# A decoder with routed experts on one core: the first two tile plans in a shorter chain of operations, and the padding rows written later

## The chip, the cores and the metric

One Trainium2 chip, one core of it. The metric is the time of one execution on the device in microseconds (us), taken as the median of several runs. TensorE (PE) multiplies matrices, VectorE (DVE) and ScalarE (ACT) work elementwise, GpSimd (POOL) works elementwise and issues indirect DMAs, and SyncE (SP) issues direct DMAs. Each engine runs its own instructions strictly in order and waits on semaphores.

## The reference, cut to what matters

Input x is 8 sequences of 256 tokens of width 128, all float32. There are three residual blocks:

```python
x = x + attention(layernorm(x), ...)          # 16 heads of 64, causal, gated
x = x + retention(layernorm(x), ctx, ctx)     # 16 heads of 8, decay masks
x = x + ffn(layernorm(x), ...)                # 12 experts of 128 -> 512 -> 128

def ffn(x, Wg, Wup, bup, Wdown, bdown):
    gate_logits = einsum('bsd,de->bse', x, Wg)
    topw, sel = top_k(gate_logits, 3)
    topw = softmax(topw)
    cw = einsum('bsk,bske->bse', topw, one_hot(sel, 12))
    h = gelu(einsum('bsd,edh->ebsh', x, Wup) + bup, approximate=False)
    y = einsum('ebsh,ehd->ebsd', h, Wdown) + bdown
    return einsum('bse,ebsd->bsd', cw, y)
```

The kernel computes only the three chosen experts of each token: 2048 tokens make 6144 rows, which are sorted by expert.

## The kernel before, in words

**Batches and steps.** One batch is one sequence (B = 8). A batch passes attention in 8 steps, one for each pair of heads; `step(cur, prev, nxt, older, s, ...)` is step `s` of batch `cur`. In the same step the engines also do pieces of the retention block and the routing of the batch before it. Batches 1 to 6 run in a hardware loop; the last batch (7) is written out. In one step DVE does `ratio` (`rr`, `rg`: the softmax denominators times the gate, which PE then transposes), `maxima` (`nmx`, which ACT's exponentials wait for), and pieces of the previous batch: `first_residual` in step 3, `read_state` in 4 and 5 (`prod`, which POOL sums up), `second_residual` in step 6 (`x2b`, then `xc`, which PE's `ffn_in` waits for).

**Routing.** DVE counts how many rows each expert has so far (`filled`), and POOL's `send` writes each token three times with an indirect DMA into the DRAM table `tokens_by_expert`, in which each expert has a region of its own of 2304 rows.

**Plans.** The experts' work is cut into tiles: 24 of 256 rows (numbers 0 to 23) and 11 of 128. A plan is a small integer table with the first row and the expert of each tile. It is made on DVE, with the same work on all partitions. `first_plan` has tiles 0 to 6 and is made in the last batch's steps 2, 3 and 5 by `early_plan`; `next_plan` has tiles 7 to 9 (`later_plan`); `plan` has tiles 10 to 23 and is made once all counts are final; `small_plan` has the rest. A link (`link(...)`) between two DVE operations is a semaphore wait for the one before.

**Padding.** The last tile of an expert reads past its rows, and these rows must hold a row number that the results' indirect DMA skips. Before the first plan is used, SP writes 768 padding rows (`PAD`) behind each expert's count as it stands after batch 5: `v_pad` is raised by DVE in step 2, SP's loop reads the row from `pad_row` and issues one DMA for each of 12 experts. POOL's `begin(B - 2)` waits until they have landed (`padded`), since its rows overwrite padding.

**SP's queue** has one order written out: the context loads, the padding loop, `load(0)` to `load(6)`, `load(7)` to `load(9)`, then `load(10)` and on. `load(n)` reads the plan and fetches tile n's rows into `xg`, one of six buffers. `load(7)` also waits until batch 6 has been sent, `load(10)` until batch 7 has.

**The tiles on PE** run as `turn_tokens(n + 1)` (two transposes of `xg`, which wait for that load), `up(n)`, `down(n - 1)`. `turn_tokens(0)` lies inside the last attention step. DVE's `tokens(n)` and `results(n)` and POOL's `scatter(n)` go with them; from tile 2 on a scatter is also held until PE has done the up product of a tile 3 or 4 further on.

Of the kernel before, what the change touches and what calls it, by code (L numbers as in the profile page):

```python
# [37 lines left out]
TILES = BIG + SMALL  # L38
DEPTH = 6
CAP = N + SLOTS  # L40
PAD = 2 * S + SLOTS
ROWS = E * CAP + SLOTS
ROW = D + 2
SKIP = 1 << 20
# [35 lines left out]
def bc(ap, dim, n):  # L80

    shape = list(ap.shape)
    return ap.unsqueeze(dim).broadcast_to(shape[:dim] + [n] + shape[dim:])


def decoder(nc, x, ctx, norm_w, wq, wkv, wout, wg, f_wg, f_wup, f_bup, f_wdown, f_bdown, tables, out):
    with ExitStack() as stack:
        def sb(name, shape, dt=F32):
            return stack.enter_context(nc.sbuf_tensor(name, shape, dt))
# [94 lines left out]
        slot_i = sb("slot_i", [P, T, TOPK], I32)  # L184
        result_row = sb("result_row", [P, T, TOPK], I32)
        packed = sb("packed", [P, T, TOPK, ROW])
        padding = sb("padding", [P, PAD // P, ROW])
        count = sb("count", [P, E])
        steps256 = sb("steps256", [P, N // SLOTS])
        steps128 = sb("steps128", [P, N // P])  # L190
# [18 lines left out]
        whole = sb("whole", [P, E])  # L209
        begun = sb("begun", [P, E])  # L210
        ahead = sb("ahead", [P, E])
        used = sb("used", [P, E])
        base = sb("base", [P, E + 1])
        jump = sb("jump", [P, E])
        first_plan = sb("first_plan", [P, 2, EARLY], I32)
# [43 lines left out]
        def halves(n):  # L259

            return HALVES if n < BIG else 1
# [106 lines left out]
        def _(sp):  # L368
# [22 lines left out]
            def load(n):  # L391
                u = n % DEPTH
                table, k = place_of(n)
                if n >= DEPTH:

                    sp.wait_ge(f_row, n - DEPTH + 1)
                if n >= DEPTH and plain(n - DEPTH):
                    sp.wait_ge(f_T, n - DEPTH + 1)
                r = sp.value_load(table[0:1, 0, k:k + 1], min_val=0, max_val=E * CAP)
                if n == 0:  # L400

                    sp.wait_ge(pe_Z, B * PAIRS)
                    sp.wait_ge(dispatched, (1 + (B - 2) * T * TOPK) * 16)
                if n == EARLY:

                    sp.wait_ge(dispatched, (1 + (B - 1) * T * TOPK) * 16)
                if n == NEXT:

                    sp.wait_ge(dispatched, (1 + B * T * TOPK) * 16)
                sp.dma_start(xg[:, u, 0:halves(n), :], xs[bass.ds(r, halves(n) * P), :].rearrange("(a p) w -> p a w", p=P)).then_inc(ld_e[u], 16)  # L410

            sp.wait_ge(v_pad, 1)
            with sp.Fori(0, E) as i:
                r = sp.value_load(pad_row[0:1, bass.ds(i, 1)], min_val=0, max_val=E * CAP - PAD)
                sp.dma_start(xs[bass.ds(r, PAD), :].rearrange("(a p) w -> p a w", p=P), padding[:, :, :]).then_inc(padded, 16)
            sp.wait_ge(v_first, 1)
            for n in range(EARLY):
                load(n)
            sp.wait_ge(v_next, 1)
            for n in range(EARLY, NEXT):  # L420
                load(n)
            sp.wait_ge(v_plan, 1)
            for n in range(NEXT, TILES):
                if n == BIG - 1:
# [28 lines left out]
        def _(pool):  # L453
# [30 lines left out]
            pool.iota(result_row[:, :, :], [[TOPK, T], [1, TOPK]], base=0, channel_multiplier=NT * TOPK).then_inc(tables_ready, 1)  # L484
            pool.memset(padding[:, :, 0:D], 0.0)
            pool.memset(padding[:, :, D + 1:ROW], 0.0).then_inc(tables_ready, 1)
            pool.iota(padding[:, :, D:D + 1].bitcast(I32), [[0, PAD // P], [0, 1]], base=SKIP, channel_multiplier=0).then_inc(tables_ready, 1)

            pool.affine_select(out=upto[:, :, :], in_=upto[:, :, :], compare_op=ALU.is_ge, fill=0.0, base=0,
                               pattern=[[1, E], [-1, E]], channel_multiplier=0).then_inc(tables_ready, 1)  # L490

            pool.wait_ge(tables_ready, 7)
            pool.dma_start(xs[E * CAP:ROWS, :].rearrange("(a p) w -> p a w", p=P), padding[:, 0:SLOTS // P, :]).then_inc(dispatched, 16)
            pool.memset(spare_p[:, :], 0.0)
            pool.wait_ge(ld_tab, 16)
            pool.wait_ge(v_split, 7)
# [85 lines left out]
                    in_=packed[:, t, k, :], in_offset=None).then_inc(dispatched, 16)  # L582

            def begin(b):
                if b == B - 2:
                    pool.wait_ge(padded, E * 16)
                pool.wait_ge(v_slot, at(b, 1, 1))
                pool.wait_ge(p_pack, at(b, 1, 1))
                carry(1)
# [627 lines left out]
        def _(dve):  # L1217
# [299 lines left out]
            for n, part in enumerate((FIRST, SECOND)):  # L1517
# [4 lines left out]
                if n == 0:  # L1522
                    x_low(0)
            dve.wait_ge(tables_ready, 8)
            dve.tensor_copy(filled[:, :], region[:, :]).then_inc(v_filled, 1)
            step(0, None, None, None, 0, chain())
            dve.wait_ge(a_wqk, 5)
# [38 lines left out]
            def early_plan(part, link):  # L1566
                if part == 0:
                    link(dve.scalar_tensor_tensor(count[:, :], filled[:, :], float(1 - SLOTS), region[:, :], ALU.add, ALU.subtract))
                    link(dve.tensor_tensor(more[:, :, :], bc(count[:, :], 2, M), bc(steps256[:, :], 1, E), ALU.is_gt))
                    link(dve.tensor_reduce(whole[:, :], more[:, :, :], AX.X, ALU.add))  # L1570
                if part == 1:
                    tile_ends(link, whole[:, :])
                    link(dve.tensor_tensor(ahead[:, :], ends[:, :], whole[:, :], ALU.subtract))
                    link(dve.tensor_scalar(ahead[:, :], ahead[:, :], -1.0, float(EARLY), ALU.mult, ALU.add))
                    link(dve.scalar_tensor_tensor(used[:, :], ahead[:, :], 0.0, whole[:, :], ALU.max, ALU.min))
                if part == 2:
                    first_rows(link, whole[:, :], SLOTS)
                    experts_past(link, EARLY)
                    tile_rows(link, EARLY, first_plan, SLOTS).then_inc(v_first, 1)

            def later_plan(part, link):

                if part == 0:
                    link(dve.scalar_tensor_tensor(count[:, :], filled[:, :], float(1 - SLOTS), region[:, :], ALU.add, ALU.subtract))
                    link(dve.tensor_tensor(more[:, :, :], bc(count[:, :], 2, M), bc(steps256[:, :], 1, E), ALU.is_gt))
                    link(dve.tensor_reduce(whole[:, :], more[:, :, :], AX.X, ALU.add))
                    link(dve.tensor_tensor(tiles_of[:, :], whole[:, :], used[:, :], ALU.subtract))
                    dve.tensor_tensor(parts[:, 1, :], filled[:, :], region[:, :], ALU.subtract)
                if part == 1:
                    tile_ends(link, tiles_of[:, :])  # L1590
                    first_rows(link, whole[:, :], SLOTS)
                if part == 2:
                    experts_past(link, NEXT - EARLY)
                    tile_rows(link, NEXT - EARLY, next_plan, SLOTS).then_inc(v_next, 1)
                if part == 3:
                    take(link, NEXT - EARLY)

# [103 lines left out]
            for s in range(2, PAIRS):  # L1701
                if s == 2:
                    dve.wait_ge(v_filled, B - 1)
                    dve.tensor_tensor(parts[:, 0, :], filled[:, :], region[:, :], ALU.subtract)
                    dve.tensor_copy(pad_row[:, :], filled[:, :]).then_inc(v_pad, 1)
                step(b, b - 1, None, None, s, link)
                if s in (2, 3, 5):
                    early_plan((2, 3, 5).index(s), link)
            for s in range(2):
                step(None, b, None, b - 1, s, link)  # L1710
            later_plan(0, link)

            first_residual(b, link)
# [19 lines left out]
            results(1)  # L1733
            route_b(b, link)
            route_c(b, link)
            later_plan(3, link)
            tokens(4)
            results(2)
# [49 lines left out]
```

## Time and profile before

| | us |
|---|---|
| median of 3 runs | 482.97 |
| lowest and highest run | 482.22, 483.41 |
| profiled execution, its time | 482.51 |
| profiled execution, its span in the trace | 480.7 |
| PE busy | 446.0 |
| DVE busy | 368.3 |
| ACT busy | 335.8 |
| POOL busy | 248.0 |

The span is what the trace covers; the time of the same execution is 1.8 us longer. Busy times are sums over the span, and a stage in which PE waits is to be looked for by time: the last batch's attention steps lie at about 300 to 342 us, the tiles from there to 460, and the rest adds up the results.

### The profile page before, as it was taken

What the parts mean: (1) busy time and instruction counts of PE and PEld (TensorE: products, weight loads), DVE (VectorE), ACT (ScalarE), POOL (GpSimd) and SP (SyncE); (2) the same over time, 40 slices, a digit from 0 to 9 for tenths busy, and PEclk for the clock granted to TensorE, in tenths of its full rate; (3) what the DMA queues carried; (4) which work ended last, traced back from release to release, by engine and by line L of the source; (5) the groups of instructions that cost most, each with busy time, mean ns of one, the idle gap of its engine ahead of it and who ended that gap; (6) DMA issues with size and microseconds to landing.
All of it is one profiled execution on the core that took longest, in us unless ns stands there. A gap on an engine that the chain in (4) does not pass through costs nothing.

```text
span 480.7 us, 12479 instructions
## 1 busy us (share of the span) xinstructions
PE 446.0 (93%) x3664; PEld 375.5 (78%) x3664; DVE 368.3 (77%) x1239; ACT 335.8 (70%) x1041; POOL 248.0 (52%) x368
## 2 busy tenths in 40 slices
PE   6899999999999999999999999896887999999980
PEld 6677878787887887778788788664666999999980
DVE  3776678897898888889789888978687766865657
ACT  3899877876877878687697787554355777676650
POOL 5220033558268376645826836664383656576650
PEclk9999999999999999999999999986998999999995
DMA  8990000000000000000000000995101132222237
GB/s 261 370 290 15 1 2 2 0 28 11 6 16 22 6 11 22 11 0 28 11 6 16 17 11 4 201 187 100 46 24 49 57 102 79 68 77 67 57 107 250
DMA packets 38278, 31.69 MB, mean 66 GB/s; under 512 B 3699, under 2 KB 33831, under 8 KB 38240
## 3 DMA queue, kind: packets, MB, share of 16 engines
q1 hardware_dynamic: 34336, 24.22, 19.4%
q0 software_dynamic: 3472, 6.49, 4.3%
q10 hardware_dynamic: 432, 0.53, 0.3%
q8 instruction: 17, 0.28, 0.2%
q14 instruction: 21, 0.17, 0.1%
HBM read 18.91 MB, written 13.04 MB: 66 GB/s over the span
## 4 chain that ended last, share of the span: by engine, by line
PE 61%; DVE 11%; POOL 10%; issue 9%; ACT 5%; DMA 3%; DVEq 0%; POOLq 0%; ACTq 0%; SPq 0%
PE zb L891 7%; PE ob L962 6%; PE zb L1180 5%; PE sc L933 5%; PE xb L1036 5%; PE ob L1180 5%; PE xb L1011 3%; PE tb_a L946 3%; POOL kv L544 3%; PE tb_b L946 2%; POOL tokens_by_expert L580 2%; PE sc L891 2%; PE sc L1150 2%; DMA p_sb<-results_by_token 2%; PE tb_a L891 2%
## 5 line engine op out<-in xcount | busy, mean ns | idle before, releaser
L647 POOL DMA_INDIRECT results_by_token<-y_sb,row_i x59 | 58.7, 994 | 36.3 <-DVE y_sb L1696 15.8
L717 ACT ACTIVATE qk<-zb 128x512 f32<-128x512 f32 x64 | 38.1, 595 | 48.9 <-PE zb L891 48.2
L724 ACT ACTIVATE p_sb<-sc,nmx 128x128 f32<-128x128 f32 x128 | 47.6, 372 | 20.5 <-DVE nmx L1299 20.0
L726 ACT ACTIVATE p_sb<-sc,nmx 128x256 f32<-128x256 f32 x128 | 61.7, 482 | 0.0
L567 POOL TENSOR_TENSOR spare_p<-tri 128x1 f32<-128x1 f32 x36 | 7.3, 203 | 104.2 <-DVE xn L1383 68.1
L962 PE MATMUL ob<-pT,v_sb 128*64 128x256 f32 (+1 forms) x512 | 57.7, 348 | 1.0 <-DVE oT L1317 1.0
L933 PE MATMUL sc<-qk 64*128 64x256 f32 (+1 forms) x512 | 57.7, 343 | 0.5 <-ACT qk L717 0.5
L580 POOL DMA_INDIRECT tokens_by_expert<-packed,slot_i x48 | 47.7, 995 | 8.9 <-issue 7.1
L933 PEld LDWEIGHTS sc<-qk 64*128 64x128 f32 x512 | 45.2, 190 | 3.6 <-ACT qk L717 0.6
L962 PEld LDWEIGHTS ob<-pT,v_sb 128*64 128x64 f32 x512 | 32.0, 140 | 20.3 <-issue 9.5
L1317 DVE TENSOR_TENSOR oT<-ob,pT 128x256 f32<-128x256 f32 x64 | 26.9, 421 | 23.1 <-PE ob L962 22.4
L1299 DVE TENSOR_REDUCE nmx<-sc 128x2 f32<-128x512 f32 x64 | 43.4, 678 | 0.0
L733 ACT ACTIVATE pT<-tb_a 128x512 f32<-128x512 f32 x64 | 39.4, 616 | 2.7 <-PE tb_b L951 2.7
L733 ACT ACTIVATE pT<-tb_b 128x512 f32<-128x512 f32 x64 | 39.9, 624 | 0.0
L1312 DVE TENSOR_TENSOR rg<-rr,gate 128x256 f32<-128x256 f32 x64 | 35.4, 554 | 2.2
L891 PE MATMUL zb<-xT_hi,wqk_hi 128*128 128x256 f32 x112 | 35.8, 320 | 0.0
L946 PE MATMUL tb_a<-ident,p_sb 128*128 128x128 f32 x192 | 32.3, 277 | 0.2
L824 ACT ACTIVATE hT<-sc,bup_sb 128x256 f32<-128x256 f32 (+1 forms) x72 | 26.0, 439 | 8.9 <-PE sc L1150 5.8
L1180 PE MATMUL zb<-wdn_all,hT 128*128 x248 | 30.7, 275 | 1.4 <-ACT hT L824 1.4
L946 PE MATMUL tb_b<-ident,p_sb 128*128 128x128 f32 x192 | 31.8, 275 | 0.0
L891 PE MATMUL zb<-xT_hi,wqk_lo 128*128 128x256 f32 x112 | 31.5, 281 | 0.0
L891 PE MATMUL zb<-xT_lo,wqk_hi 128*128 128x256 f32 x112 | 31.3, 279 | 0.0
(316 smaller groups left out, 1309.8 us busy)
## 6 DMA issues: line engine op xcount, KB each, us to landing
tokens_by_expert<-padding SPq DMA_DIRECT2D x12, 390.0 KB
xg<-tokens_by_expert SPq DMA_DIRECT2D x24, 130.0 KB, 2.3
wup_all<-in_L_ffn_Wup SPq DMA_DIRECT2D x1, 3072.0 KB, 15.2
wdn_all<-in_L_ffn_Wdown SPq DMA_DIRECT2D x12, 256.0 KB, 4.9
wkv_sb<-in_L_attn_Wkv SPq DMA_DIRECT2D x2, 512.0 KB, 6.5
ctx_b<-in_ctx SPq DMA_DIRECT2D x8, 128.0 KB, 2.1
results_by_token<-y_sb,row_i POOLq DMA_INDIRECT x59
x_all<-in_x SPq DMA_DIRECT2D x1, 896.0 KB, 10.3
```

The costliest lines, as they stand in the source:

```text
L580: pool.indirect_dma_start(out=xs, out_offset=bass.IndirectOffsetOnAxis(ap=slot_i[:, t, k:k + 1], axis=0), in_=packed[:, t, k, :], in_offse ...
L647: pool.indirect_dma_start(out=ys, out_offset=bass.IndirectOffsetOnAxis(ap=row_i[:, u, a:a + 1], axis=0), in_=y_sb[:, u, a, :], in_offset=None,
L717: act.activation(qk[:, :, :].rearrange("p h j -> p (h j)"), zb[:, :], ACT.Copy).then_inc(a_qk, 1)
L724: act.activation(p_sb[:, w, h, 0:P], sc[:, k, S:S + P], ACT.Exp, bias=nmx[:, w, 0, n:n + 1], accum_out=total[:, w, 0, h:h + 1])
L726: act.activation(p_sb[:, w, h, P:3 * P], sc[:, k, 0:S], ACT.Exp, bias=nmx[:, w, 1, n:n + 1], accum_out=total[:, w, 1, h:h + 1]).then_inc(a ...
L733: ins = act.activation(pT[:, s % 2, h, :], tb[h][:, :], ACT.Copy)
L891: ins = pe.matmul(o, lhs[l], rhs[m], start=(n == 0), stop=(last and n == 2), skip_group_check=True)
L933: ins = pe.matmul(sc[:, score_bank(w, h), o:o + n], qk[r, 0, t * P:(t + 1) * P], qk[r, 1, 0:n], start=False, stop=(t == 0), skip_group_che ...
L946: pe.transpose(tb[h][:, k * P:(k + 1) * P], p_sb[:, s % 2, h, k * P:(k + 1) * P], ident[:, :])
L962: ins = pe.matmul(ob[h * DH:(h + 1) * DH, t * P:S], v_sb[:, t, 2 * s + h, :], pT[:, s % 2, h, t * S:(2 + t) * P], start=(t == 0), stop=(t ...
L1180: ins = pe.matmul(ffn_out(n)[:, a * D:(a + 1) * D], hT[:, n % 2, k, a * P:(a + 1) * P], wdn_all[:, bass.ds(e, 1), k, :].rearrange("p a d - ...
L1299: dve.tensor_reduce(nmx[:, w, 1, :], sc[:, w:w + 2, 0:S], AX.X, ALU.max, negate=True).then_inc(v_nm, 1)
```

## The change: what it does, and the diff

It has three parts. (1) The arithmetic of the first two plans is rewritten: the jump from one expert's region to the next is made from the number of whole tiles alone, and a row is a sum of steps with the tile's own 256 rows as a thirteenth term; the last operation is one conversion of both rows of the table. Operations that only later plans need (`ahead`, `used`) move behind step 1 of the last pipeline turn. `early_plan` is now dealt over steps 2, 3, 4 and 5. (2) The padding shrinks from 768 rows an expert to 128. (3) The padding is written behind the final counts: `v_pad` is raised after the last batch's routing, and SP's padding loop stands between `load(9)` and `load(10)`; `load(10)` waits for it, and POOL's `begin(B - 2)` no longer does.

```diff
-PAD = 2 * S + SLOTS
+PAD = P
...
         def load(n):
...
                 if n == NEXT:
 
                     sp.wait_ge(dispatched, (1 + B * T * TOPK) * 16)
+                    sp.wait_ge(padded, E * 16)
...
-            sp.wait_ge(v_pad, 1)
-            with sp.Fori(0, E) as i:
-                r = sp.value_load(pad_row[0:1, bass.ds(i, 1)], min_val=0, max_val=E * CAP - PAD)
-                sp.dma_start(xs[bass.ds(r, PAD), :].rearrange("(a p) w -> p a w", p=P), padding[:, :, :]).then_inc(padded, 16)
             sp.wait_ge(v_first, 1)
             for n in range(EARLY):
                 load(n)
             sp.wait_ge(v_next, 1)
             for n in range(EARLY, NEXT):
                 load(n)
+            sp.wait_ge(v_pad, 1)
+            with sp.Fori(0, E) as i:
+                r = sp.value_load(pad_row[0:1, bass.ds(i, 1)], min_val=0, max_val=E * CAP - PAD)
+                sp.dma_start(xs[bass.ds(r, PAD), :], padding[:, 0, :]).then_inc(padded, 16)
             sp.wait_ge(v_plan, 1)
             for n in range(NEXT, TILES):
...
             def begin(b):
-                if b == B - 2:
-                    pool.wait_ge(padded, E * 16)
                 pool.wait_ge(v_slot, at(b, 1, 1))
...
             dve.wait_ge(tables_ready, 8)
+            dve.tensor_scalar(steps_on[:, :, E], tau[:, 0:EARLY], float(SLOTS), None, ALU.mult)
+            dve.memset(used_all[:, E:E + 1], 0.0)
+            dve.memset(capped[:, :, 1], float(E * CAP))
...
                 if part == 1:
+                    dve.tensor_scalar(jump[:, :], whole[:, :], float(-SLOTS), float(CAP), ALU.mult, ALU.add)
                     tile_ends(link, whole[:, :])
-                    link(dve.tensor_tensor(ahead[:, :], ends[:, :], whole[:, :], ALU.subtract))
-                    link(dve.tensor_scalar(ahead[:, :], ahead[:, :], -1.0, float(EARLY), ALU.mult, ALU.add))
+                if part == 2:
+                    first_tiles(link, EARLY, first_plan)
+                if part == 3:
+                    last_rows(link, EARLY, first_plan).then_inc(v_first, 1)
+                if part == 4:
+                    link(dve.scalar_tensor_tensor(ahead[:, :], whole[:, :], float(EARLY), ends[:, :], ALU.add, ALU.subtract))
                     link(dve.scalar_tensor_tensor(used[:, :], ahead[:, :], 0.0, whole[:, :], ALU.max, ALU.min))
-                if part == 2:
-                    first_rows(link, whole[:, :], SLOTS)
-                    experts_past(link, EARLY)
-                    tile_rows(link, EARLY, first_plan, SLOTS).then_inc(v_first, 1)
+
+            def first_tiles(link, n, table):
+
+                link(dve.tensor_tensor(past[:, 0:n, :], bc(ends[:, :], 1, n), bc(tau[:, 0:n], 2, E), ALU.is_le))
+                link(dve.tensor_tensor(steps_on[:, 0:n, 0:E], past[:, 0:n, :], bc(jump[:, :], 1, n), ALU.mult))
+                dve.tensor_reduce(tiles_f[:, 1, 0:n], past[:, 0:n, 0:E - 1], AX.X, ALU.add)
+
+            def last_rows(link, n, table):
+
+                link(dve.tensor_reduce(capped[:, 0:n, 0], steps_on[:, 0:n, :], AX.X, ALU.add))
+                link(dve.tensor_reduce(tiles_f[:, 0, 0:n], capped[:, 0:n, :], AX.X, ALU.min))
+                return dve.tensor_copy(table[:, :, :], tiles_f[:, :, 0:n])
...
                 if s == 2:
                     dve.wait_ge(v_filled, B - 1)
                     dve.tensor_tensor(parts[:, 0, :], filled[:, :], region[:, :], ALU.subtract)
-                    dve.tensor_copy(pad_row[:, :], filled[:, :]).then_inc(v_pad, 1)
                 step(b, b - 1, None, None, s, link)
-                if s in (2, 3, 5):
-                    early_plan((2, 3, 5).index(s), link)
+                if s in (2, 3, 4, 5):
+                    early_plan(s - 2, link)
             for s in range(2):
                 step(None, b, None, b - 1, s, link)
+            early_plan(4, link)
             later_plan(0, link)
...
             route_b(b, link)
             route_c(b, link)
+            dve.tensor_copy(pad_row[:, :], filled[:, :]).then_inc(v_pad, 1)
             later_plan(3, link)
```

`later_plan` (tiles 7 to 9) is rewritten in the same way: its last part has 6 operations instead of 7, its middle part 6 instead of 5.

On DVE, at the end of the last batch's step 5 (after the last `prod`), the kernel before has the whole end of the first plan:

```order
L1365 TENSOR_TENSOR prod<-xb,qt 128x512 [waits p_ret,pe_RET]
L1549 TENSOR_TENSOR begun<-whole,ends 128x12
L1550 SCALAR_TENSOR_TENSOR base<-begun,region 128x12 [waits v_chain]
L1551 TENSOR_TENSOR jump<-base 128x12 [waits v_chain]
L1555 TENSOR_TENSOR past<-ends,tau 128x84 [waits v_chain]
L1556 TENSOR_TENSOR moved<-past,jump 128x84 [waits v_chain]
L1560 TENSOR_REDUCE eid<-past 128x7 [waits v_chain]
L1561 TENSOR_REDUCE rows<-moved 128x7
L1562 TENSOR_SCALAR first_plan<-eid 128x7 [waits v_chain]
L1563 SCALAR_TENSOR_TENSOR rows<-tau,rows 128x7
L1564 TENSOR_SCALAR first_plan<-rows,base 128x7 [waits v_chain]
L1311 RECIPROCAL rr<-total 128x4 [waits a_P]
```

The changed kernel has at the same place (its lines are some 3 higher for the same code, `prod` being L1368 and `rr` L1314):

```order
L1368 TENSOR_TENSOR prod<-xb,qt 128x512 [waits p_ret,pe_RET]
L1596 TENSOR_REDUCE capped<-steps_on 128x7
L1597 TENSOR_REDUCE tiles_f<-capped 128x7 [waits v_chain]
L1598 CAST first_plan<-tiles_f 128x14 [waits v_chain]
L1314 RECIPROCAL rr<-total 128x4 [waits a_P]
L1315 TENSOR_TENSOR rg<-rr,gate 128x256 [waits v_chain]
```

Ten plan operations between `prod` and `rr` have become three. Three others now stand at the end of step 4, behind the last refinement of `brs` (L1237), where before `rr` followed at once:

```order
L1237 SCALAR_TENSOR_TENSOR brs<-nwt,guess 128x2 [waits v_chain]
L1590 TENSOR_TENSOR past<-ends,tau 128x84 [waits v_chain]
L1591 TENSOR_TENSOR steps_on<-past,jump 128x7x12 [waits v_chain]
L1592 TENSOR_REDUCE tiles_f<-past 128x7 [waits v_chain]
L1314 RECIPROCAL rr<-total 128x4 [waits a_P]
```

So step 4 gains three operations of which it had none. On SP, between the third fetch of `next_plan` (`load(9)`) and `load(10)`, where `plan` followed directly, the changed kernel has the padding loop (12 turns of L425 and L426):

```order
L415 DMA xg<-tokens_by_expert 128x2x130
L424 UNCONDITIONAL_BRANCH [waits v_pad]
L424 ISA
L425 TENSOR_LOAD pad_row
L425 ISA x2
L426 ISA
L426 DMA tokens_by_expert<-padding 128x130
L424 REGISTER_ALU
L424 COMPARE_AND_BRANCH
L403 TENSOR_LOAD plan [waits f_T,f_row,v_plan]
L403 ISA x2
L415 ISA [waits padded,dispatched]
```

The loop has the instructions that it had at its old place before `load(0)`, with a DMA of 128 rows in place of 768, and the load behind it now also waits for `padded`.

## Rows read from the trace of the kernel before

**Rows 1.** The chain that ended last: start us, us, what
```profile
325.13 2.61 DVE first_plan L1562
...
333.05 0.69 PE xb L1043 x2
```

**Rows 2.** PE by time: start us, us, what, idle before and its releaser
```profile
313.20 0.33 PE L951 MATMUL tb_a<-ident,rg 128*128 128x128 f32 x1 [2.81 <-DVE rg L1312]
...
328.67 0.48 PE L951 MATMUL tb_a<-ident,rg 128*128 128x128 f32 x1 [4.01 <-DVE rg L1312]
...
390.96 0.38 PE L1134 MATMUL sc<-ident,xg 128*128 128x128 f32 x2
```

**Rows 3.** By stretch: length, busy of PE, PEld, DVE, ACT, POOL, granted clock, DMA
```profile
327.20:337.30 10.10, 8.13 (x44) 6.09 (x44) 8.41 (x29) 6.04 (x23) 2.95 (x4) 0.50 0.39 85
...
368.10:371.50 3.40, 3.40 (x18) 2.98 (x18) 3.10 (x17) 1.75 (x3) 1.92 (x4) 0.50 0.21 54
371.50:391.00 19.50, 19.50 (x136) 18.32 (x135) 12.40 (x60) 14.97 (x35) 12.00 (x14) 1.00 0.27 77
```

**Rows 4.** DVE by time, the plan's operations and their neighbours
```profile
300.07 0.17 DVE L1705 CAST pad_row<-filled 128x12 int32<-128x12 f32 x1
...
309.86 0.62 DVE L1544 TENSOR_TENSOR uptot<-upto,whole 128x144 f32<-128x144 f32 x1
...
310.86 0.30 DVE L1573 TENSOR_TENSOR ahead<-ends,whole 128x12 f32<-128x12 f32 x1
...
311.65 0.43 DVE L1575 SCALAR_TENSOR_TENSOR used<-ahead,whole 128x12 f32<-128x12 f32 x1
312.12 0.18 DVE L1311 RECIPROCAL rr<-total 128x4 f32<-128x4 f32 x1
...
321.07 0.42 DVE L1317 TENSOR_TENSOR oT<-ob,pT 128x256 f32<-128x256 f32 x1 [0.84 <-PE ob L962]
322.20 0.69 DVE L1365 TENSOR_TENSOR prod<-xb,qt 128x512 f32<-128x512 f32 x1 [0.70 <-PE xb L1036]
322.81 0.16 DVE L1549 TENSOR_TENSOR begun<-whole,ends 128x12 f32<-128x12 f32 x1
...
323.97 0.34 DVE L1555 TENSOR_TENSOR past<-ends,tau 128x84 f32<-128x84 f32 x1
...
324.71 0.24 DVE L1560 TENSOR_REDUCE eid<-past 128x7 f32<-128x84 f32 x1
...
327.98 0.17 DVE L1311 RECIPROCAL rr<-total 128x4 f32<-128x4 f32 x1
...
329.46 0.60 DVE L1376 SCALAR_TENSOR_TENSOR x2b<-ret,brs,x1b 128x128 f32<-128x128 f32 x2
...
372.20 0.16 DVE L1433 TENSOR_SCALAR result_row<-result_row 128x6 int32<-128x6 int32 x1
```

**Rows 5.** POOL by time
```profile
309.59 0.73 POOL L511 TENSOR_TENSOR kt<-kq 128x256 f32<-128x256 f32 x1
...
322.97 0.73 POOL L553 TENSOR_TENSOR sum<-prod 128x256 f32<-128x256 f32 x1 [1.07 <-DVE prod L1365]
...
324.72 0.99 POOL L580 DMA_INDIRECT tokens_by_expert<-packed,slot_i  x1 [0.15 <-issue]
325.74 1.96 POOL L544 TENSOR_TENSOR wkv_sb<-kt,ctx_b 128x1024 f32<-128x1024 f32 x1
```

**Rows 6.** SP's issues: durations ns min/median/max, first and last start
```profile
L415 SPq DMA_DIRECT2D tokens_by_expert<-padding x12: 375/376/2122, 301.4 to 320.6; - x12
```

**Rows 7.** The tile xg: the same columns, and issue to landing
```profile
L1134 PE MATMUL sc<-ident,xg x59: 272/273/454, 338.4 to 461.9; 128*128 128x128 f32 x59
...
L410 SPq DMA_DIRECT2D xg<-tokens_by_expert x35: 332/373/394, 331.1 to 453.4; - x35
...
DMA to landing us min/median/max: 1.8/2.2/3.5
```

**Rows 8.** SP by time, the load of tile 10 first
```profile
382.65 1.56 SPq L410 DMA_DIRECT2D xg<-tokens_by_expert  x2
```

More of the change, by code:

```diff
@@ L186, in decoder @@
         packed = sb("packed", [P, T, TOPK, ROW])
-        padding = sb("padding", [P, PAD // P, ROW])
+        padding = sb("padding", [P, HALVES, ROW])
         count = sb("count", [P, E])
@@ L211, in decoder @@
         ahead = sb("ahead", [P, E])
-        used = sb("used", [P, E])
+        used_all = sb("used_all", [P, E + 1])
+        used = used_all[:, 0:E]
+        steps_on = sb("steps_on", [P, EARLY, E + 1])
+        capped = sb("capped", [P, EARLY, 2])
+        tiles_f = sb("tiles_f", [P, 2, EARLY])
         base = sb("base", [P, E + 1])
@@ L486, in _ @@
             pool.memset(padding[:, :, D + 1:ROW], 0.0).then_inc(tables_ready, 1)
-            pool.iota(padding[:, :, D:D + 1].bitcast(I32), [[0, PAD // P], [0, 1]], base=SKIP, channel_multiplier=0).then_inc(tables_ready, 1)
+            pool.iota(padding[:, :, D:D + 1].bitcast(I32), [[0, HALVES], [0, 1]], base=SKIP, channel_multiplier=0).then_inc(tables_ready, 1)
             pool.affine_select(out=upto[:, :, :], in_=upto[:, :, :], compare_op=ALU.is_ge, fill=0.0, base=0,
@@ L492, in _ @@
             pool.wait_ge(tables_ready, 7)
-            pool.dma_start(xs[E * CAP:ROWS, :].rearrange("(a p) w -> p a w", p=P), padding[:, 0:SLOTS // P, :]).then_inc(dispatched, 16)
+            pool.dma_start(xs[E * CAP:ROWS, :].rearrange("(a p) w -> p a w", p=P), padding[:, :, :]).then_inc(dispatched, 16)
             pool.memset(spare_p[:, :], 0.0)
@@ L1586, in later_plan @@
                     link(dve.tensor_reduce(whole[:, :], more[:, :, :], AX.X, ALU.add))
-                    link(dve.tensor_tensor(tiles_of[:, :], whole[:, :], used[:, :], ALU.subtract))
                     dve.tensor_tensor(parts[:, 1, :], filled[:, :], region[:, :], ALU.subtract)
                 if part == 1:
+                    link(dve.tensor_tensor(tiles_of[:, :], whole[:, :], used[:, :], ALU.subtract))
+                    dve.tensor_tensor(jump[:, :], used_all[:, 1:E + 1], whole[:, :], ALU.subtract)
                     tile_ends(link, tiles_of[:, :])
-                    first_rows(link, whole[:, :], SLOTS)
+                    dve.tensor_scalar(jump[:, :], jump[:, :], float(SLOTS), float(CAP), ALU.mult, ALU.add)
+                    n = NEXT - EARLY
+                    link(dve.scalar_tensor_tensor(steps_on[:, 0:n, E], used_all[:, 0:1].broadcast_to([P, n]), float(SLOTS), steps_on[:, 0:n, E], ALU.mult, ALU.add))
                 if part == 2:
-                    experts_past(link, NEXT - EARLY)
-                    tile_rows(link, NEXT - EARLY, next_plan, SLOTS).then_inc(v_next, 1)
+                    first_tiles(link, NEXT - EARLY, next_plan)
+                    last_rows(link, NEXT - EARLY, next_plan).then_inc(v_next, 1)
                 if part == 3:
```

## The prediction, as it stood before the changed kernel was run

> **What bounds the kernel now.** The chain that ended last comes first, because the shares of the page mix stages. In the last batch's attention steps it runs through DVE: the first plan's conversion takes 2.61 us on it, and PE's transposes for `ffn_in` follow at 333.05 [rows 1]. The PE timeline says the same from the other side: PE waits 2.81 us and then 4.01 us for DVE's `rg` [rows 2]. The table by stretch adds the clock: TensorE is granted half speed, 1.2 GHz, through 327.2 to 337.3, behind the 4.01 us wait, and also through 368.1 to 371.5, behind another gap [rows 3]. So DVE's order in steps 3 to 6 costs time twice. In the tiles it is otherwise: from 371.5 to 391.0 PE is busy in all 19.50 us at full clock [rows 3], so whatever makes PE wait there is added whole. The third thing to read is SP. Its 12 padding issues start at 301.4 and end at 320.6 [rows 6], the first tile load goes out at 331.1 and is used from 338.4 [rows 7], and tile 10's load goes out at 382.65 [rows 8] for transposes at 390.96 [rows 2].
>
> **Step 3.** Removed are `ahead` and `used`, from 310.86 to the start of `rr` at 312.12: 1.26 us [rows 4]. Added is the TENSOR_SCALAR for `jump`, 0.16 to 0.17 us by L1433 [rows 4]. It would start at 309.86, inside POOL's L511, which ends at 310.32 [rows 5]. Two rows show that such an operation waits for POOL: L1562 has 7 numbers to convert and ends at 327.74, just behind L544's end at 327.70 [rows 1, 5]. I take the wait to 310.32 as its cost, 0.46. Gain: 1.26 - 0.46 = **0.8 us**.
>
> **Step 4.** Added are `past`, the product and one reduction: 0.34 + 0.34 + 0.24 (L1555 twice and L1560 [rows 4]), about 0.95 us with their links. Behind them stand `rr`, `rg`, `nmx`, hence PE's transposes and ACT's exponentials. What covers them is DVE's idle time in step 5, 0.84 before `oT` and 0.70 before `prod` [rows 4]. Bounds: nothing to 0.95; I take **0.1** lost, since 1.54 us of idle time follows before DVE is on the path again.
>
> On this step a rule of the Trainium skill speaks against the change. L1544, a TENSOR_TENSOR, took 0.62 us in POOL's L511 [rows 4, 5]: it was held for part of it. The Trainium skill's SBUF — State Buffer, section "Who interferes with whom", says that a DVE instruction with two SBUF inputs contends with a GpSimd instruction that reads SBUF, and that the loser blocks fully. By the row the two new products cost what I took. By the rule, if each met a POOL operation of L553's length, the step would lose the whole 0.95 and some more, and the forecast would be some 0.9 us higher.
>
> **Step 5.** Before, the plan's end lasts from 322.81 to 327.98, 5.17 us [rows 4]. Now there are two reductions, 0.24 each, and a CAST of 0.17 (L1705 [rows 4]). The CAST is of the kind that waits for POOL, whose L553 ends at 323.70 [rows 5]: the plan ends at about 323.75, after 0.94 us. At this place **4.2 us** go.
>
> **Where this stall goes.** Next on DVE are `rr`, `rg`, `nmx`, then the two L1376 of `x2b`, 1.48 us behind `rr` (329.46 - 327.98 [rows 4]): at 323.75 + 1.48 = 325.2. POOL is then inside its indirect DMA (324.72 to 325.71), with L544 right behind it to 327.70 [rows 5]. L1562 began at 325.13 and got in neither between them nor before [rows 1, 5]. So I let the pair wait until 327.75 and end at 328.35 instead of 330.06: 1.7 of the 4.2 us arrive at `xc` and `ffn_in`, and the other 2.5 us become a wait for POOL. If both slip in ahead, all 4.2 arrive. PE still waits some 3 to 4 us for `xc`, so I leave the half clock behind it as it is. Total of the gain: 0.8 - 0.1 + 1.7 = **2.4 us**, with bounds of 1.0 (step 4 not covered, a little more work at half clock) and 6.5 (all 4.2, plus 1.6 of clock).
>
> **Edits that I cost at nothing.** The three set-up operations at the start stand before DVE's wait for the first scores. The two operations moved behind the last step 1 (0.43 each at worst, by L1575 [rows 4]) lie in the time in which PE projects; uncovered, 0.4 to 0.9 us. `later_plan` has the same count within one. The 768-row DMAs leave the stretch 301 to 323; the loads of `first_plan`, which wait for sent rows, can only start sooner than 331.1 [rows 7], and POOL's dropped wait had long been fulfilled.
>
> **The padding at its new place.** `v_pad` follows L1433, which ends at 372.36 [rows 4]. In before, the first padding issue is at 301.38, 1.14 us behind the CAST's end at 300.24 [rows 4, 6]; the twelfth is at 320.6, so 11 turns take 19.2, or 1.75 each. Near the end issues slowed (the longest took 2.12 [rows 6]), which 128-row DMAs won't do; I count 1.71 us a turn, 18.8. The loop is 7 register and load instructions on SP for one issue of 0.375, so smaller DMAs hardly shorten it. Last issue: 372.4 + 1.1 + 18.8 = 392.3. Landing, by the nearest row, 2.2 (1.8 to 3.5 [rows 7]): 394.5. Only then does `load(10)` issue, which takes 2.2 again: 396.8. Before it was issued at 382.65 [rows 8], 8.3 us ahead of its use; now PE, which wants it at 390.96 [rows 2], waits **5.8 us**. The gain of the attention steps doesn't help: it moves `v_pad` and PE's arrival alike. Behind PE's transposes stand `up(9)` and `down(8)`, and PE has nothing else. Later loads follow 1.2 us apart (two issues within 1.56 [rows 8]), a tile takes 3.7, so only tile 10 is late. Bounds: 5.0 (landings of 1.8) to 7.0.
>
> **The clock behind it.** Behind its 4.01 us wait PE worked at 1.2 GHz for 10.1 us, and in 368.1 to 371.5 it did so for 3.4 us [rows 2, 3]. A wait of 5.8 will bring the same; at half clock 3.4 us of PE time do the work of 1.7, and PE bounds the tiles. I take **2.0 us**, with bounds of 0 and 5.1 (half of 10.1).
>
> **Sum.** 482.5 (the profiled execution) - 2.4 + 5.8 + 2.0 = 487.9. That execution lies 0.46 below the median of the three runs, so for a median I say **488.0 us**, slower by 1.0%.
>
> **The rivals.**
> - *A larger gain in attention.* `x2b` slips in before POOL's L544, or PE no longer falls to half clock in step 4. Gain 5: 482.5 - 5 + 5.8 + 2 = 485.3; if the clock also holds at tile 10, 483.3. For it: DVE reaches `x2b` near 325.2, and a tenth or two decides. Against: two operations must get through. Chance 0.24.
> - *The gain is eaten.* Step 4's operations are held by POOL's L553 (0.73 [rows 5]) as L1544 was by L511, the half clock of 327 to 337 moves onto the path, and the one at tile 10 lasts 10 us: 482.5 - 0.5 + 5.8 + 4 = 491.8. Chance 0.14.
> - *The loop is done in time* (the other sign). Then the kernel gains 2.4 to 480.1. It needs the twelfth padding DMA issued by 390.96 - 2.2 - 2.2 = 386.5, that is (386.5 - 373.5)/11 = 1.18 us a turn in place of 1.71. For it: every turn of before ran beside the writes of the turns ahead of it, and the trace has none without. Against: the two issues of `load` within 1.56 us [rows 8] show that even straight code needs 1.2 us from one to the next. Chance 0.07.
>
> **How the numbers follow.** The forecast has 0.55, with a range of its own of 486 to 490.5. The range for 8 in 10 is 483.6 to 491.3: it takes the larger gain down to where the clock also holds, and the eaten gain up to its near part. A measurement of this kernel tells about 0.3%, 1.45 us: same is 481.5 to 484.4. Faster 0.07 (the loop in time); same 0.11 (the low third of the larger gain, and a little of the others); slower 0.82.
>
> **What would show it.** In the changed profile: three plan operations between `prod` and `rr` in step 5, under 1.2 us together; PE's 4.01 us wait for `rg` gone, and one of about 3 to 4 for `xc` in its place; L544 on POOL with `x2b` held until its end; SP's twelve padding issues some 1.7 us apart from about 371 on, ending near 390; a PE wait of 5 to 7 us at the transposes of tile 10, released by a DMA of `xg`, then half clock. The prediction is wrong if the turns take under 1.2 us, if PE finds `xc` ready without a wait, or if the stall at tile 10 is given back by a later wait that shrinks with it.

## The result, and the profile after

The changed kernel takes 485.16 us (median of 20 runs, 482.82 to 489.78) against 482.12 (median of 20 runs, 479.88 to 486.00) of the kernel before in the same comparison: ratio 1.0069, 95% interval 1.0046 to 1.0092. It is slower by 0.7%, 3 us. Here and below, medians and ratios leave out slow runs, those over 1.5% above the fastest of the same kernel. The forecast was 1.0% slower; direction and range (483.6 to 491.3) hold, while 485.16 lies just below the likeliest case's own range of 486 to 490.5. Of the 2.8 us that 488.0 was too high, 0.85 is the kernel before itself, whose median of 20 runs is 482.12 where that of the first three was 482.97.

The page of the changed kernel looks like that of before: PE is busy 446.1 us instead of 446.0, DVE 365.7 instead of 368.3, and only by time can the change be found. Its span is 483.3 us instead of 480.7.

The waits of PE by line (total, times, longest) show the exchange. The wait for `rg` of 4.0 us is gone, a wait for `xc` of 3.8 and one for a DMA of `xg` have come:

```profile
PE xb L1046 <- DVE xc L1337: 4.4, 2, 3.8
PE sc L1137 <- DMA xg<-tokens_by_expert: 4.0, 1, 4.0
```

**Attention steps, on DVE by time.** They answer to [rows 4]; the pair `x2b` is to be read beside [rows 5].

```profile
309.57 0.49 DVE L1578 TENSOR_SCALAR jump<-whole 128x12 f32<-128x12 f32 x1
...
310.64 0.18 DVE L1314 RECIPROCAL rr<-total 128x4 f32<-128x4 f32 x1
...
315.25 0.16 DVE L1236 SCALAR_TENSOR_TENSOR nwt<-nwa,brs 128x2 f32<-128x2 f32 x1
...
315.64 0.73 DVE L1590 TENSOR_TENSOR past<-ends,tau 128x84 f32<-128x84 f32 x1
316.40 0.45 DVE L1591 TENSOR_TENSOR steps_on<-past,jump 128x84 f32<-128x84 f32 x1
316.88 0.23 DVE L1592 TENSOR_REDUCE tiles_f<-past 128x7 f32<-128x77 f32 x1
...
320.54 0.69 DVE L1368 TENSOR_TENSOR prod<-xb,qt 128x512 f32<-128x512 f32 x1 [0.96 <-PE xb L1039]
321.15 0.24 DVE L1596 TENSOR_REDUCE capped<-steps_on 128x7 f32<-128x91 f32 x1
...
321.62 0.45 DVE L1598 CAST first_plan<-tiles_f 128x14 int32<-128x14 f32 x1
321.99 0.16 DVE L1314 RECIPROCAL rr<-total 128x4 f32<-128x4 f32 x1
...
323.66 2.85 DVE L1379 SCALAR_TENSOR_TENSOR x2b<-ret,brs,x1b 128x128 f32<-128x128 f32 x2
```

The plan's end in step 5 lasts from 321.15 to 321.99, 0.84 us instead of 5.17. The `x2b` pair takes 2.85 us instead of 0.60 and ends at 326.51. POOL's product, which holds it, ends at 326.09:

```profile
324.12 1.97 POOL L549 TENSOR_TENSOR wkv_sb<-kt,ctx_b 128x1024 f32<-128x1024 f32 x1
```

**The tiles.** Tile 10's transposes on PE, the waits and what follows them:

```profile
329.48 0.69 PE L1046 MATMUL xb<-ident,xc 128*128 128x128 f32 x2 [3.75 <-DVE xc L1337]
...
372.80 0.38 PE L1137 MATMUL sc<-ident,xg 128*128 128x128 f32 x2
...
383.99 0.38 PE L1137 MATMUL sc<-ident,xg 128*128 128x128 f32 x2
...
391.93 0.69 PE L1137 MATMUL sc<-ident,xg 128*128 128x128 f32 x2 [4.04 <-DMA xg<-tokens_by_expert]
...
398.45 0.38 PE L1137 MATMUL sc<-ident,xg 128*128 128x128 f32 x2
...
412.19 0.38 PE L1137 MATMUL sc<-ident,xg 128*128 128x128 f32 x2
...
422.49 0.38 PE L1137 MATMUL sc<-ident,xg 128*128 128x128 f32 x2
```

These are tiles 6, 9, 10, 11, 15 and 18. In the trace of before, tiles 6, 11, 15 and 18 stand here:

```profile
376.03 0.38 PE L1134 MATMUL sc<-ident,xg 128*128 128x128 f32 x2
...
394.69 0.38 PE L1134 MATMUL sc<-ident,xg 128*128 128x128 f32 x2
...
409.33 0.41 PE L1134 MATMUL sc<-ident,xg 128*128 128x128 f32 x2 [0.74 <-DVE wup_lo L1677]
...
419.88 0.38 PE L1134 MATMUL sc<-ident,xg 128*128 128x128 f32 x2
```

Subtracting gives the whole account. At tile 6 the changed kernel is 3.23 us ahead. At tile 10 (390.96 before [rows 2]) it is 0.97 behind, so 4.2 went into the wait (the row shows 4.04 of it as idle time). At tile 11 it is 3.76 behind, 2.8 more. At tile 15 it is 2.86 behind: 0.9 came back, and there before had a wait of 0.74 that the changed kernel does not have. At tile 18 it is 2.61 behind, and so it stays; the spans differ by 2.6.

The 2.8 us are the clock. The table by stretch (length, PE's busy time, granted clock, DMA share, GB/s) of the changed kernel:

```profile
313.40:316.90 3.50, 3.26 (x24) 1.00 0.06 19
329.31:336.14 6.83, 6.56 (x32) 0.50 0.34 84
...
390.75:397.58 6.83, 5.65 (x19) 0.50 0.47 117
```

PE was busy in all 17.80 us from 370.0 to 387.8, then came the wait, and then half clock for 6.83 us. Half of the 5.65 us of work in them is 2.8. Around `ffn_in` the half clock lasted 6.83 us too, where before it lasted 10.2 (the stretch 327.2 to 337.3 of [rows 3]). In step 4, at 313.4 to 316.9, the changed kernel had full clock. The trace of before had half clock there:

```profile
313.48:316.89 3.41, 3.41 (x18) 0.50 1.34 174
```

**The loop.** The chain shows one turn of SP's loop, from one issue to the next (start, us, what; L424 is the loop's own instructions, L425 the load of the row, L426 the DMA):

```profile
384.79 0.34 SPq L426
...
385.18 0.04 SPq L424
...
385.51 0.34 SPq L425
...
386.30 0.33 SPq L426
...
387.80 1.69 DMA tokens_by_expert<-padding
...
389.71 2.17 DMA xg<-tokens_by_expert
```

The issues of all twelve, and the loads of their rows:

```profile
L426 SPq DMA_DIRECT2D tokens_by_expert<-padding x12: 332/336/433, 371.0 to 387.8; - x12
L425 SPq TENSOR_LOAD <-pad_row x12: 322/338/432, 370.2 to 387.0; - x12
```

The eleven turns from the first issue to the last take 1.53 us each: (387.8 - 371.0)/11.

### The profile page after: what moved, and what is told of

Same layout as the page of the kernel before. It is cut to its first block, busy times and chain, and to the rows that moved or that the text cites. A ratio compares the mean times of both kernels' runs of the same rounds, so it can differ in the third digit from the quotient of the medians.

```text
span 483.3 us, 12477 instructions
## 1 busy us (share of the span) xinstructions
PE 446.1 (92%) x3664; PEld 376.8 (78%) x3664; DVE 365.7 (76%) x1237; ACT 336.0 (70%) x1041; POOL 248.2 (51%) x368
## 4 chain that ended last, share of the span: by engine, by line
PE 49%; POOL 16%; issue 12%; DVE 10%; ACT 5%; DMA 4%; SPq 3%; POOLq 0%; DVEq 0%; ACTq 0%
PE zb L894 6%; PE ob L965 5%; PE ob L1183 5%; PE zb L1183 4%; PE xb L1039 4%; POOL kv L549 4%; PE sc L936 4%; POOL tokens_by_expert L585 4%; POOL kq L513 3%; PE tb_a L949 2%; PE tb_b L949 2%; PE sc L894 2%; DMA p_sb<-results_by_token 2%; POOL kq L511 2%; PE xb L1014 2%
## 5 line engine op out<-in xcount | busy, mean ns | idle before, releaser
L965 PE MATMUL ob<-pT,v_sb 128*64 128x256 f32 (+1 forms) x512 | 56.4, 342 | 0.4 <-DVE oT L1320 0.4
L1368 DVE TENSOR_TENSOR prod<-xb,qt 128x512 f32<-128x512 f32 x30 | 20.6, 688 | 14.0 <-PE xb L1039 7.7
```

What stands on the lines that cost most here:

```text
L965: ins = pe.matmul(ob[h * DH:(h + 1) * DH, t * P:S], v_sb[:, t, 2 * s + h, :], pT[:, s % 2, h, t * S:(2 + t) * P], start=(t == 0), stop=(t ...
```

## Experiments

The expectations stand as they were written ahead of the runs. The ratios are to the kernel before in the same comparison: median 482.92 us for e1 to e4, 482.28 for e5 to e8. A ratio is not the quotient of the two medians, and differs from it by up to 0.3%.

### e1_plan_only: the new plans, the padding as before

```diff
-PAD = P
+PAD = 2 * S + SLOTS
...
+            sp.wait_ge(v_pad, 1)
+            with sp.Fori(0, E) as i:
+                r = sp.value_load(pad_row[0:1, bass.ds(i, 1)], ...)
+                sp.dma_start(xs[bass.ds(r, PAD), :]..., bc(padding[:, 0, :], 1, PAD // P)).then_inc(padded, 16)
             sp.wait_ge(v_first, 1)
```

with `v_pad` and POOL's wait in their old places, and without the loop behind `load(9)` and the wait of `load(10)` for it.

> This is the changed kernel with the padding as it was before: 768 rows an expert, written ahead of the first tile load, waited for by POOL. Theory A (the two parts are independent; the new plan alone makes the gain in the attention steps, the padding loop alone makes the loss at tile 10): transposes of tile 9 about 3.2 us sooner than before, no wait of PE at tile 10, PE's wait for xc of 3 to 4 us still there; time 3.2 us under before, ratio 0.993. Theory B (a part of the gain in the attention steps comes from the 768-row writes that left the stretch 301 to 323): tile 9 only 1 to 2 us sooner, ratio 0.996 to 0.998.

Measured: 479.51 us, ratio 0.9937, 95% interval 0.9902 to 0.9972. The wait at tile 10 is gone. In this trace there was a half-clock stretch in step 4, as in before, so it measures the gain at `ffn_in` without a difference of clock in step 4. `ffn_in` begins at 330.55 against 333.05 [rows 1]: 2.50 us.

```profile
330.55 0.44 PE L1047 MATMUL xb<-ident,xc 128*128 128x128 f32 x2 [3.76 <-DVE xc L1338]
```

Tiles 9 and 10 (388.02) start 2.94 us ahead of before, as Theory A has it. The plans' rewriting is faster by 3 us, and the loss is all in the padding. e2 shows that from the other side.

### e2_pad_only: the old plans, the padding moved and shrunk

```diff
-PAD = 2 * S + SLOTS
+PAD = P
...
             for n in range(EARLY, NEXT):
                 load(n)
+            sp.wait_ge(v_pad, 1)
+            with sp.Fori(0, E) as i:
+                r = sp.value_load(pad_row[0:1, bass.ds(i, 1)], ...)
+                sp.dma_start(xs[bass.ds(r, PAD), :], padding[:, 0, :]).then_inc(padded, 16)
```

The old loop ahead of `load(0)`, the old `v_pad` and POOL's wait are gone, and `load(10)` waits for `padded`, as in the changed kernel.

> This is the kernel before with only the padding moved and shrunk (128 rows an expert, behind the final counts, waited for by the load of tile 10). Theory A: attention steps as before (rg waits of 2.8 and 4.0 us on PE), then PE waits about 4.2 us at tile 10, half clock behind it costs 1.5 to 2.8, and about 1 us is given back by tile 15: time 4.5 to 6 us over before, ratio 1.010 to 1.012. Theory B: the attention steps gain 1 to 2 us already, ratio 1.007 to 1.009.

Measured: 488.88 us, ratio 1.0134, interval 1.0071 to 1.0197.

```profile
394.70 0.69 PE L1133 MATMUL sc<-ident,xg 128*128 128x128 f32 x2 [4.25 <-DMA xg<-tokens_by_expert]
```

Tile 10 is 3.74 late against before, tile 11 (401.07) 6.38. The wait is as long as in the changed kernel, though PE arrives here 2.6 us later (tile 9 starts at 386.56 instead of 383.99): the gain of the attention steps moves `v_pad` and PE alike, as the prediction said. The two halves add up: 0.63% gained (e1) and 1.34% lost (e2) make 0.71%, and the changed kernel loses 0.69%.

### e3_unrolled: the changed kernel with the padding loop written out

```diff
-            with sp.Fori(0, E) as i:
-                r = sp.value_load(pad_row[0:1, bass.ds(i, 1)], ...)
+            for i in range(E):
+                r = sp.value_load(pad_row[0:1, i:i + 1], ...)
```

> This is the changed kernel with SP's padding loop written out, with constant places in pad_row, so that a turn costs what a tile load's does (1.15 us) instead of 1.53. Theory A (the number and length of the turns make tile 10 late): the twelfth padding issue about 12.7 us behind the first instead of 16.8, tile 10's rows land within 0.5 us of PE's arrival, no half clock there; ratio 0.993 to 0.994, 3 us under before. Theory C (the landing of the padding writes, or the queue behind them, makes it late): the wait stays at 3 us or more and the ratio over 1.002.

Measured: 479.74 us (median of 11 runs), ratio 0.9956, interval 0.9918 to 0.9994. Issues from 369.4 to 381.6, 1.11 us each, and PE does not wait at tile 10.

```profile
L426 SPq DMA_DIRECT2D tokens_by_expert<-padding x12: 332/332/382, 369.4 to 381.6; - x12
```

The same twelve writes of the same size at the same place cost 4.0 us of waiting in one form and none in the other. It is the length of the turns.

### e4_products_late: POOL's first product of the step behind keep(B - 2)

```diff
-            products(0, kv_last).then_inc(p_kv, 1)
             keep(B - 2)
+            products(0, kv_last).then_inc(p_kv, 1)
```

> This is the changed kernel with POOL's first kv_last product moved behind its copy of x2b. Theory A (in step 6 DVE's x2b pair is held by this product): the pair takes 0.6 to 1.3 us instead of 2.85, then the operation for brs is held instead, by two products in a row, up to 3.5 us; xc comes out within 1 us of where it was, either way, so the time stays within 0.3% of the changed kernel (ratio 1.003 to 1.010). Theory D (the pair is slow for another reason): it still takes 2.8 us.

Measured: 486.25 us (median of 9 runs), ratio 1.0043, interval 1.0000 to 1.0087, which holds the changed kernel's 1.0069: no difference is shown between the two.

```profile
324.72 0.60 DVE L1379 SCALAR_TENSOR_TENSOR x2b<-ret,brs,x1b 128x128 f32<-128x128 f32 x2
...
326.16 1.71 DVE L1335 TENSOR_SCALAR brs<-bmv 128x2 f32<-128x2 f32 x1
327.78 2.25 DVE L1337 TENSOR_SCALAR xc<-x2b,bmv 128x128 f32<-128x128 f32 x2
```

```profile
325.90 3.85 POOL L549 TENSOR_TENSOR wkv_sb<-kt,ctx_b 128x1024 f32<-128x1024 f32 x2
```

With the product out of the way `x2b` takes its 0.60 us again. So the product held it. But the two products, now one behind the other from 325.90 to 329.75, then hold `brs` and `xc`, and PE still waits 3.30 us for `xc`.

### e5_move_unrolled: the old plans, the padding moved, shrunk and written out

The edit is that of e2_pad_only with the two lines of e3_unrolled.

> The kernel before with the padding's 12 writes moved behind load(9) and shrunk to 128 rows, as in e2_pad_only, but written out one after the other instead of in a loop over a register. The plans are those of before. Theory A (the move costs only what the turns of the loop last): e2_pad_only's issues ran from 373.6 to 390.6 us, 1.55 us a turn; written out they took 1.11 us each in e3_unrolled, so the last is issued about 4.8 us sooner and the wait of 4.25 us at tile 10 falls to nothing, with it the half clock behind it. The time is that of the kernel before, or up to 0.7 us less (tile 9 was 0.67 us sooner in e2_pad_only): ratio 0.998 to 1.001. Theory B (the writes cost something at tiles 8 to 12 by themselves, in traffic or in what SyncE no longer issues in time for tiles 10 and 11): ratio 1.003 to 1.008, with waits of 1 to 3 us there.

Measured: 482.09 us, ratio 1.0001, interval 0.9975 to 1.0026; issues from 373.9 to 386.1, no wait at tile 10. The move costs nothing when the turns are short. It gains nothing either.

### e6_two_a_turn: six turns of two writes

```diff
-            with sp.Fori(0, E) as i:
-                r = sp.value_load(pad_row[0:1, bass.ds(i, 1)], ...)
-                sp.dma_start(xs[bass.ds(r, PAD), :], padding[:, 0, :]).then_inc(padded, 16)
+            with sp.Fori(0, E // 2) as i:
+                for j in (0, E // 2):
+                    r = sp.value_load(pad_row[0:1, j:j + E // 2][:, bass.ds(i, 1)], ...)
+                    sp.dma_start(xs[bass.ds(r, PAD), :], padding[:, 0, :]).then_inc(padded, 16)
```

> The changed kernel with the padding loop run 6 times, two writes a turn (expert i and expert i + 6). The number of writes, their sizes and their register addresses stay. In the changed kernel 12 turns took 16.8 us from first issue to last (1.53 us each), written out 12.2 us (1.11 each). Theory A (the 0.42 us between them belong to a turn: its branch and counter): five turns' worth are left, the last issue is at 12.2 + 5 x 0.42 = 14.3 us behind the first, 2.5 us sooner than in the changed kernel, and the wait of 4.0 us at tile 10 is about 1.6 us; time about 482 to 483.5. Theory B (they belong to each load and write whose address is worked out from a register): the last issue stays at about 16.8 us, the wait at 4 us and the time at that of the changed kernel.

Measured: 483.02 us (median of 11 runs), ratio 1.0013, interval 0.9983 to 1.0043, between the loop (1.0069) and the written-out form (0.9956).

```profile
L427 SPq DMA_DIRECT2D tokens_by_expert<-padding x12: 332/336/495, 369.5 to 384.5; - x12
```

```profile
389.48 0.69 PE L1138 MATMUL sc<-ident,xg 128*128 128x128 f32 x2 [3.95 <-DMA xg<-tokens_by_expert]
```

First to last took 15.0 us instead of 16.8: most of the cost belongs to the turn, as Theory A has it, though 1.8 us are saved and not the 2.5 expected. In this trace's chain the second write of a turn is issued 1.17 us behind the first (377.79 to 378.96), and the next turn's first 1.51 behind that (to 380.47). So 0.34 us go with the turn; what the remaining 0.08 above the 1.09 of the written-out form belong to is not shown. The wait stayed near 4 us, where Theory A had 1.6. In this execution PE was never at half clock between 363 and 367, and reached tile 9 2.4 us sooner than in the changed kernel's trace (tile 9 at 381.63 against 383.99). Tile 10's data were there 2.45 us sooner too (389.48 against 391.93): 1.5 because the first issue came sooner, 1.8 by the turns, less 0.8 because the last write took 2.47 us to land instead of 1.69:

```profile
384.46 2.47 DMA tokens_by_expert<-padding
```

Why it took longer is not shown. So the length of the wait in one trace is no measure of the loop, and Theory B's "wait at 4 us" came true for another reason than B's.

### e7_unrolled_again and e8_plan_only_again: which version is best

> The same kernel as e3_unrolled, beside e8_plan_only_again on one chip, to tell which of the two is the better version. Theory A (both lack the wait at tile 10; this one has both planning gains and none of the 768-row writes): 479 to 480.5, ratio 0.992 to 0.996, and not slower than e8_plan_only_again. Theory B (the order of the first comparison, 479.5 with the old padding and 480.7 with the written-out loop, was real): 1 us above it again.

> The same kernel as e1_plan_only, beside e7_unrolled_again. Theory A: 479.5 to 481, ratio 0.993 to 0.997. Theory B: 1 us below e7_unrolled_again.

Measured: e7 480.58 us, ratio 0.9961, interval 0.9935 to 0.9988; e8 479.16 us, ratio 0.9926, interval 0.9898 to 0.9954. By their intervals both forms are faster than the kernel before in both comparisons, and they do not reach up to the changed kernel's 1.0069. Which of the two is better is less clear. In the first comparison their medians were 0.2 us apart, less than the runs can tell; in this one e8 is 1.4 us faster, to within 1.2 by the spread of the runs (an estimate). So Theory B, 1 us in favour of the old padding, is likely and not certain. e7's trace has a wait that e3's lacks:

```profile
388.67 0.44 PE L1137 MATMUL sc<-ident,xg 128*128 128x128 f32 x2 [0.72 <-DMA xg<-tokens_by_expert]
```

Its load of tile 10 took longer, by the chain:

```profile
385.03 3.60 DMA xg<-tokens_by_expert
```

Written out, the loop ends just in time, without a margin for a load of 3.60 us. In these two traces this explains half: e7 is 0.82 us behind e8 at tile 9 already (384.06 against 383.24), with 6.83 us of half clock around `ffn_in` where e8 has 3.41, and at tile 11 it is 1.54 behind.

## Why the prediction was right, and where its sizes were off

**Direction and place.** Right, and shown by e1 and e2: the plans gain, the padding's place costs more. By the ratios the plans are worth 0.6 to 0.7% (e1, e8), 3.0 to 3.6 us, and the padding costs 1.3% when added alone (e2), 6.5 us. The forecast had 2.4 and 7.8. The net loss is thus little more than half of the 5.4 us forecast. In the terms below three errors made the forecast too high (0.8, 1.6 and 1.15 us) and one too low (0.8), so they hardly cancel: the range held by its lower part, which belongs to the rival of a larger gain, and with PE's clock in step 4 one cause of that rival did come about. That is partly luck.

**Step 3, forecast gain 0.8.** `rr` now starts at 310.64 instead of 312.12 [rows 4], but DVE's operations ahead of the plan's lie some 0.3 sooner in this trace, so 1.2 us are gained; PE's wait for `rg` fell from 2.81 [rows 2] to 1.54, 1.3 us. The `jump` took 0.49 and not 0.62 (0.16 and the 0.46 of waiting), and `uptot` behind it took 0.29 where it had taken 0.62 [rows 4]. The prediction added a wait for POOL's product to the one that `uptot` had; in fact the wait went from one to the other.

**Step 4, forecast loss 0.1.** The three operations took 1.47 us and not 0.95, from 315.64 to 317.11. The first was held by POOL's L558 of 0.73 us:

```profile
315.53 0.73 POOL L558 TENSOR_TENSOR sum<-prod 128x256 f32<-128x256 f32 x1
```

`past` and that L558 end within 0.11 us of each other. But in before the same product (L553 there, from 317.09 to 317.82) had held `nwt`, which the changed kernel has done ahead of it in 0.16 us:

```profile
317.11 0.72 DVE L1233 SCALAR_TENSOR_TENSOR nwt<-nwa,brs 128x2 f32<-128x2 f32 x1
```

So the hold was not added either, it went from `nwt` to `past`: 1.47 less 0.56 is 0.9 us, the 0.95 of the prediction's rows. DVE still stood idle for 0.96 us before `prod` in step 5, and PE did not wait for this step's `rg`, so the longer time was covered. The row agrees with the rule weighed in the prediction, of the Trainium skill's SBUF — State Buffer, section "Who interferes with whom", as to who is held. The price worked out by that rule was not paid, since before paid for the same hold and since slack lay behind the place.

**Steps 3 and 4 together.** `prod` of step 5 starts at 320.54 instead of 322.20 [rows 4], 1.66 sooner against a forecast of 0.7. Of this 1.07 is the clock: in before PE had half speed from 313.48 to 316.89, in the changed kernel's trace not. In e1's trace, which has half clock there too, the same `prod` starts at 321.61, 0.59 sooner. e8 is the same kernel as e1; its trace has full clock there and `prod` at 320.57. So this microsecond is not the same in every execution. That it has nothing to do with the change is not shown, and the traces speak against it: all three with the old plans (before, e2, e5) have the half clock in step 4, and of the seven with the new ones only e1 and e4.

**Step 5 and `x2b`.** 4.2 us forecast to go, 4.33 went (5.17 to 0.84). The pair was forecast to be held by POOL's product, with 1.7 us arriving at `xc`; it was held (2.85 us), and `ffn_in` moved by 2.50 in e1, where 0.59 had arrived from the steps ahead: 1.9 passed. e4 shows the cause by taking it away.

**Total gain.** 2.4 forecast, 2.50 at the same clock in step 4 (e1), 3.57 at `ffn_in` in the changed kernel's trace. By tile 6 these have become 2.93 (376.03 less e1's 373.10) and 3.23. The prediction left the half clock around `ffn_in` as it was; it was 10.2 us long in before, 6.8 in the changed kernel's trace and 3.4 in e1's. The rival "a larger gain" named PE's clock in step 4 as one of its two causes; that cause came about in the trace, the other (`x2b` slipping in) did not.

**The wait at tile 10, forecast 5.8.** This is the term that was mis-sized: lost were 4.2, below the prediction's bounds of 5.0 to 7.0. In the time of before (the changed kernel's plus 3.23), the first issue is at 374.2 and not 373.5, 0.7 later than forecast, since the CAST for `v_pad` came later against PE than L1433 had. The turns are 1.53 us and not 1.71, 2.0 less over 11; the last write landed after 1.69 and not 2.2, 0.5 less. `load(10)` took 2.17, as forecast. 0.7 - 2.0 - 0.5 gives 1.8 less. Measured are 1.6, since 0.2 us pass between the landing and the issue of `load(10)`, which the prediction left out. The step of the prediction that failed is "smaller DMAs hardly shorten it": the loop's load of the row took 0.34 us in the median. In before, beside the large writes, it took 0.475, and the issue 0.376 instead of 0.336; together that is the 0.18 us a turn:

```profile
L414 SPq TENSOR_LOAD <-pad_row x12: 420/475/567, 300.4 to 319.6; - x12
```

Every run that shrank the writes also moved them, so whether their size or the other traffic at the old place made the turns longer is not shown.

**The loop in time.** This rival needed 1.18 us a turn. The loop does not reach it, written out it does with 1.11 (e3), and the time then falls below that of before, as the rival had it. The prediction's argument against it, that two loads in straight code need 1.2 us, was near the truth for straight code; what a turn has on top was not separated from it.

**The clock behind the wait.** 2.0 forecast, 2.8 measured, within its bounds of 0 to 5.1.

**What was not in the sum.** 1.15 us came back behind tile 10: 0.9 up to tile 15, where before waited 0.74 us, and 0.25 up to tile 18. The prediction named this as something that would make it wrong, and put no size on it. The other traces agree: the six without a long wait at tile 10 (before, e1, e3, e5, e7, e8) have a wait at tile 15 or 16, the four with one do not. What that wait of before is for is not settled: the profile puts it down to a DVE operation, and POOL's scatters stand one behind the other there in before.

**Sum by the trace.** 480.7 - 3.23 + 4.20 + 2.79 - 1.15 = 483.3, the span.

## What to carry to other kernels

When writes are moved in a queue, count the turn of the loop from issue to issue, loads and branches included, and set it against the time that remains until the load behind it is needed: here 0.42 us a turn, times eleven, decided between a gain and a loss. Twelve issues are few enough to be written out. Judge the two halves of such a change apart: the gain in the plans was real and as large as the net loss, and the padding could have stayed where it was.

Where an operation on DVE becomes early, look at what POOL does at the new time. More than half of the 4.3 us freed in step 5 went into a wait for a product of POOL's that had held the plan's own conversion before. And when an operation is added where POOL holds DVE, ask whether a neighbour was held there before: in steps 3 and 4 the hold changed hands and was paid once.

## What the runs showed of the hardware

**A turn with and without its loop.** The chain of e7 shows one write from issue to issue, for comparison with the turn above:

```profile
381.00 0.33 SPq L426
...
381.38 0.27 SPq L425
...
382.09 0.33 SPq L426
```

1.09 us against 1.51. The loop's own instructions put 0.33 us between the issue and the load of the next row (385.18 to 385.51), and the load itself takes 0.34 instead of 0.27.

**When POOL's product takes hold.** In e1 `x2b` started at 324.73 and took 2.85 us; in e4 it started at 324.72 and took 0.60. In both the indirect DMA on POOL began at 324.17 or 324.18. One operation of the pair takes 0.34 us in the median, and in e1 the first of them took 2.58:

```profile
L1380 DVE SCALAR_TENSOR_TENSOR x2b<-ret,brs,x1b x16: 335/340/2584, 79.1 to 358.6; 128x128 f32<-128x128 f32 x16
```

The product's row begins only 0.46 us behind the start of that operation, when it should have been done for 0.12:

```profile
324.18 0.98 POOL L584 DMA_INDIRECT tokens_by_expert<-packed,slot_i  x1 [0.16 <-issue]
325.19 1.96 POOL L548 TENSOR_TENSOR wkv_sb<-kt,ctx_b 128x1024 f32<-128x1024 f32 x1
```

By the records, then, the hold begins 0.12 us or more ahead of the product's recorded start. Starts on POOL are rough in the profile, so this tells how to read such rows and not what the engine does inside. The indirect DMA by itself did not hold the pair.

**The clock differs from one execution to the next.** e1 and e8 are one and the same kernel. By stretch, e1's trace, then e8's:

```profile
313.88:317.29 3.41, 3.41 (x16) 0.50 1.27 149
```

```profile
313.00:317.00 4.00, 3.33 (x24) 1.00 1.29 170
```

The same stage ran at half clock in one and at full clock in the other. Each run's mean granted clock shows that the plans shift the odds: it is above 0.975 in 15 of the 22 runs of e1 and e8, and in 1 of the 62 runs of the kernel before in the same comparisons. A single trace is good for about 1 us here, and smaller terms have to be read from places where both traces have the same clock.
